# Graph block: clearing and low parts of the first pass moved to GpSimd, leftover keys moved to VectorE

**Profile.** One profiled execution on the slowest core, in us unless ns is written; L12 is line 12 of the kernel. 1 busy time (PEld: TensorE's weight loads), 2 busy tenths in 40 slices (PEclk: granted clock), 3 DMA queues, 4 the chain that ended last, 5 costly groups with the idle time before them and its releaser, 6 DMA issues.

```text
span 610.7 us, 14491 instructions
## 1 busy us (share of the span) xinstructions
PE 536.6 (88%) x4515; PEld 463.4 (76%) x4516; DVE 475.5 (78%) x1893; ACT 255.0 (42%) x694; POOL 412.2 (67%) x443
## 2 busy tenths in 40 slices
PE   2428998979999879999999899999997999999960
PEld 1425665658998768999999789999996999998850
DVE  6984887886567498888777888888889788788765
ACT  2963543325776524344434333333332444443331
POOL 6646777776777777777777777777777777750004
PEclk9668999997999999999999999999998999999995
DMA  9546678784555644444444444444444444440006
GB/s 240 141 135 183 177 203 260 212 253 126 155 156 164 187 135 128 131 129 131 132 132 133 132 129 138 141 134 132 133 130 130 133 131 132 132 116 17 2 1 210
DMA packets 58777, 87.30 MB, mean 143 GB/s; under 512 B 13310, under 2 KB 45581, under 8 KB 58702
## 3 DMA queue, kind: packets, MB, share of 16 engines
q0 software_dynamic: 18816, 51.41, 29.9%
q1 hardware_dynamic: 38864, 33.38, 18.4%
q10 hardware_dynamic: 1022, 1.59, 0.9%
HBM read 70.33 MB, written 16.00 MB: 141 GB/s over the span
## 4 chain that ended last, share of the span: by engine, by line
PE 73%; DVE 14%; ACT 4%; issue 3%; DMA 2%; DVEq 1%; POOL 1%; SPq 0%
PE bank L1541 14%; PE bank L1554 13%; PE bank L1522 13%; PE bank L1326 9%; PE bank L1390 5%; PE bank L1512 3%; PE bank L1474 3%; PE bank L1464 3%; PE bank L1304 2%; PE bank L1330 2%; PE bank L1398 2%; DVE node_w L1291 2%; ACT acc L602 1%; DVE acc L959 1%; DMA acc<-in_x 1%
## 5 line engine op out<-in xcount | busy, mean ns | idle before, releaser
L527 POOL DMA_INDIRECT rows<-table,src_t x392 | 376.7, 961 | 131.6 <-issue 103.0
L1326 PEld LDWEIGHTS bank<-onehot,rows 128*128 128x128 f16 x1568 | 87.0, 99 | 40.0 <-issue 30.7
L1326 PE MATMUL bank<-onehot,rows 128*128 128x96 f16 x1568 | 98.2, 207 | 15.5 <-DVE onehot L899 5.8
L912 DVE TENSOR_TENSOR acc<-bank,acc 128x192 f32 x196 | 69.1, 353 | 45.4 <-PE bank L1330 43.1
L1522 PE MATMUL bank<-node_w,acc 128*125 128x256 f32 x400 | 96.1, 383 | 0.0
L1541 PE MATMUL bank<-ctmp,node_w 128*128 128x125 f32 x800 | 95.6, 277 | 0.3
L1541 PEld LDWEIGHTS bank<-ctmp,node_w 128*128 128x128 f32 x800 | 91.4, 192 | 1.3 <-ACT ctmp L715 1.3
L1554 PE MATMUL bank<-node_w,work 128*125 128x256 f32 x400 | 90.9, 379 | 0.0
L899 DVE TENSOR_SCALAR onehot<-keyrow,key_t 128x96 f16<-128x96 f16 x392 | 83.0, 267 | 7.4 <-PE bank L1330 1.1
L1522 PEld LDWEIGHTS bank<-node_w,acc 128*125 128x125 f32 x400 | 73.2, 188 | 10.2
L1554 PEld LDWEIGHTS bank<-node_w,work 128*125 128x125 f32 x400 | 72.9, 188 | 9.9
(11 more groups left out here) (242 smaller groups left out, 786.5 us busy)
## 6 DMA issues: line engine op xcount, KB each, us to landing
rows<-table,src_t POOLq DMA_INDIRECT x392
xt_d<-acc SPq DMA_DIRECT2D x25, 125.0 KB
work<-xt_d SPq DMA_DIRECT2D x25, 125.0 KB
work<-xn_d SPq DMA_DIRECT2D x24, 128.0 KB
work<-base_d SPq DMA_DIRECT2D x24, 128.0 KB
xn_d<-acc SPq DMA_DIRECT2D x25, 112.0 KB
base_d<-work SPq DMA_DIRECT2D x25, 112.0 KB
out<-node_w SPq DMA_DIRECT2D x5, 560.0 KB
```

The source lines that it names most:

```text
L527: return pool.indirect_dma_start(into, None, table, bass.IndirectOffsetOnAxis(ap=idx, axis=0))
L912: dve.tensor_tensor(acc4[:, :, :, ds(col, NODES)], sums, acc4[:, :, :, ds(col, NODES)], ALU.add)
L1326: pe.matmul(bank[b][:, h * WIN:(h + 1) * WIN], rows_k[k][:, part * C + h * P:part * C + (h + 1) * P], hot_k[k], start=k == 0 and part == 0 ...
```

**Timings so far.**

| what | value |
|---|---|
| time, median of 3 | 612.42 us |
| the profiled execution's own time | 612.55 us |
| its span in the trace | 610.7 us |
| TensorE busy | 536.6 us (88%) |
| VectorE busy | 475.5 us (78%) |
| GpSimd busy | 412.2 us (67%) |
| ScalarE busy | 255.0 us (42%) |

**Reference program.**

```python
xn = layernorm(x)
x = x + gnn(xn) + mix(xn)        # mix: attention without softmax, summed over all nodes
x = x + ffn(layernorm(x))        # a gated half of the nodes gets the ffn
# gnn: for each relation r
#   msg = where(type == r, (xn @ rel_w[r])[src], 0)
#   out += segment_sum(msg, dst) / max(count, 1)
# h = tanh(u0) * a + xn * (1 - a)
```

**Change tried.**

- All clearing of the planes is on GpSimd: planes 0 to 4 ahead of the edges, 5 to 7 after the casts of the edges.
- VectorE inverts the first chunk's deviation before it takes the second chunk's statistics.
- The low parts of chunks 4 to 7 (13 of 25 tiles) are made by GpSimd; those of chunks 0 to 3 stay on VectorE.
- The six operations on keys outside their group move from GpSimd to VectorE, one in each of key steps 3 to 8, with the key and the base in place of the target.
- TensorE turns the sources and bases ahead of the bias, and the keys ahead of the split bias's turn.
- Each chunk's table store has a semaphore of its own; ScalarE waits for a chunk's store only at its first tile, and takes the query weights at key step 2 instead of before the stage.

```diff
@@ GpSimd
-            pool.memset(planes[:, 0:CLEARED, 0:LOW], 0.0).then_inc(acc_cleared, 1)
+            for first, end in ((0, 3), (3, 5)):
+                pool.memset(planes[:, first:end, 0:LOW], 0.0).then_inc(acc_cleared, 1)
...
             pool.sem_inc(keys_ready, 1)
+            pool.memset(planes[:, 5:2 * RELS, 0:LOW], 0.0).then_inc(acc_cleared, 1)
...
-            pool.tensor_scalar(tmp_g, key_f, -0.5, None, ALU.is_lt)
-            pool.tensor_scalar(out_g, key_f, WIN - 0.5, None, ALU.is_gt)
...
-            link(pool.tensor_scalar(left_f, left_f, -1e6, None, ALU.add))
-            pool.sem_inc(left_made, 1)
+            for i in range(CHUNKS[POOL_CHUNK][0], TILES):
+                pool.wait_ge(hi_done, i + 1)
+                pool.tensor_tensor(tab(i)[:TOK, C:2 * C], xs(i)[:TOK], tab(i)[:TOK, 0:C], ALU.subtract)\
+                    .then_inc(pool_lo_done, 1)
...
-            pool.wait_ge(table_stored, 16 * 2 * len(CHUNKS))
+            for c in range(len(CHUNKS)):
+                pool.wait_ge(table_stored[c], 16 * 2)
@@ ScalarE
-                if c + 1 < len(CHUNKS):
+                if 0 < c < len(CHUNKS) - 1:
                     deviation(c + 1)
                 normalize(c)
+                if c == 0:
+                    deviation(1)
...
-            act.wait_ge(table_stored, 16 * 2 * len(CHUNKS))
...
+                if i == 2:
+                    take_queries()
                 if i < TILES:
+                    if i in first_tiles:
+                        act.wait_ge(table_stored[first_tiles[i]], 16 * 2)
                     act.wait_ge(turned, i + 1)
@@ VectorE
-            dve.memset(planes[:, CLEARED:CLEARED + 2, 0:LOW], 0.0)
...
             take_stats(0)
+            invert_deviation(0)
+            take_stats(1)
             for c in range(len(CHUNKS)):
-                if c + 1 < len(CHUNKS):
+                if 0 < c < len(CHUNKS) - 1:
                     take_stats(c + 1)
-                if c == 0:
-                    dve.memset(planes[:, CLEARED + 2:2 * RELS, 0:LOW], 0.0).then_inc(rest_zeroed, 1)
-                invert_deviation(c)
                 if c > 0:
+                    invert_deviation(c)
+                if 0 < c <= POOL_CHUNK:
                     low_parts(c - 1)
...
-            low_parts(len(CHUNKS) - 1)
+            def left_keys(n):
+                if n == 0:
+                    dve.wait_ge(keys_made, 1)
+                    dve.tensor_scalar(base4_g[0:BLOCKS[0]], base_g[0:BLOCKS[0]], float(RELS), 1e6, ALU.mult, ALU.add)
+                    dve.tensor_scalar(tmp_g, key_f, -0.5, None, ALU.is_lt).then_inc(left_link, 1)
+                if n == 1:
+                    dve.tensor_scalar(out_g, key_f, WIN - 0.5, None, ALU.is_gt).then_inc(left_link, 1)
...                                            # n = 2 to 5: add, add, mult, add
             for i in range(TILES + 2):
                 kv_step(i)
+                if 3 <= i < 9:
+                    left_keys(i - 3)
@@ TensorE
+            pe.wait_ge(keys_ready, 1)
+            turn_edges(5, src_f).then_inc(prep_turned, 1)
+            pe.wait_ge(bases_ready, 1)
+            turn_columns(0, base_g).then_inc(prep_turned, 1)
             pe.wait_ge(wkv_ready, 1)             # then the bias's columns and their centering
...
+            pe.wait_ge(keys_made, 1)
+            turn_edges(6, key_f).then_inc(prep_turned, 1)
             pe.wait_ge(bias_split_done, 1)       # then the turn of the split bias
...
```

More of the change, by code:

```diff
@@ L46 @@
 PLANE_TILES = 4
-CLEARED = 3
 CHUNKS = ((0, 2), (2, 4), (4, 8), (8, 12), (12, 16), (16, 20), (20, 24), (24, 25))
 LEFT_AT = 14
+POOL_CHUNK = 4
 DVE_TILES = 15
@@ L238, in gps_block @@
         gthird = work[:, 1264:1266]
+        base4_g = work[:, 1266:1268]
         left_t = work[:, 1300:1300 + 2 * GROUPS].rearrange("p (s g) -> p s g", s=2)
@@ L300, in gps_block @@
             "pool_link dve_link act_link pool_consts keys_ready acc_cleared")
-        bases_ready, flags_ready, keys_made, rest_zeroed = sems("bases_ready flags_ready keys_made rest_zeroed")
+        bases_ready, flags_ready, keys_made = sems("bases_ready flags_ready keys_made")
         left_made, prep_turned, src_ready, rows_ready, keys_in_place, any_ready, rest_cleared = sems(
@@ L304, in gps_block @@
         x_loaded = [sem(f"x_loaded{c}") for c in range(len(CHUNKS))]
-        table_stored = sem("table_stored")
+        table_stored = [sem(f"table_stored{c}") for c in range(len(CHUNKS))]
         rows_stored = sem("rows_stored")
@@ L310, in gps_block @@
             "wkv_turned wkvt_ready wkv_centered centering_ready bias_turned bias_taken bias_split_done bias_parts_in")
-        xn_done, hi_done, lo_done, turned, xt_done = sems(
-            "xn_done hi_done lo_done turned xt_done")
+        xn_done, hi_done, lo_done, pool_lo_done, turned, xt_done, left_link = sems(
+            "xn_done hi_done lo_done pool_lo_done turned xt_done left_link")
         k_totalled, kv_done, squared, var_done, kstd_done, kstd_link, kvn_done, kv_summed, vrow_zero = sems(
@@ L391, in _ @@
             for c, (lo, hi) in enumerate(CHUNKS):
-                sp.wait_ge(lo_done, hi)
+                if c < POOL_CHUNK:
+                    sp.wait_ge(lo_done, hi)
+                else:
+                    sp.wait_ge(pool_lo_done, hi - CHUNKS[POOL_CHUNK][0])
                 for first, n in SPREAD:
                     sp.dma_start(table[lo * TOK:hi * TOK, :].rearrange("(t p) n -> p t n", p=TOK)[first:first + n],
-                                 rows_of(lo, hi)[first:first + n, :, C:2 * C].bitcast(f16)).then_inc(table_stored, 16)
+                                 rows_of(lo, hi)[first:first + n, :, C:2 * C].bitcast(f16)).then_inc(table_stored[c], 16)
             sp.wait_ge(wq_ready, 1)
@@ L645, in _, with take_queries @@
                     take_bases()
[L647 to L650, removed]
-            act.wait_ge(table_stored, 16 * 2 * len(CHUNKS))
+            def take_queries():
+                for a in range(2):
+                    last = act.activation(wq[:, a, :].rearrange("p (h j) -> p h j", h=HEADS),
+                                          wqkv[:, a, :].rearrange("p (h t j) -> p h t j", h=HEADS, t=3)[:, :, 0, :], ACT.Copy)
+                last.then_inc(wq_ready, 1)
+            first_tiles = {lo: c for c, (lo, hi) in enumerate(CHUNKS)}
             def kv_step(i):
                 s = i - 1
+                if i == 2:
+                    take_queries()
                 if i < TILES:
+                    if i in first_tiles:
+                        act.wait_ge(table_stored[first_tiles[i]], 16 * 2)
                     act.wait_ge(turned, i + 1)
@@ L890, in _ @@
                     take_keys()
-            low_parts(len(CHUNKS) - 1)
+            def left_keys(n):
+                wide = [BLOCKS[0], 2, GROUP]
+                if n == 0:
[4 more added lines that the diff above has]
+                    dve.tensor_scalar(out_g, key_f, WIN - 0.5, None, ALU.is_gt).then_inc(left_link, 1)
+                if n == 2:
+                    dve.wait_ge(left_link, 1)
+                    dve.tensor_tensor(left_f, key_f, base4_g[0:BLOCKS[0]].rearrange("p (b o) -> p b o", o=1).broadcast_to(wide),
+                                      ALU.add).then_inc(left_link, 1)
+                if n == 3:
+                    dve.wait_ge(left_link, 2)
+                    dve.tensor_tensor(tmp_g, tmp_g, out_g, ALU.add).then_inc(left_link, 1)
+                if n == 4:
+                    dve.wait_ge(left_link, 4)
+                    dve.tensor_tensor(left_f, left_f, tmp_g, ALU.mult).then_inc(left_link, 1)
+                if n == 5:
+                    dve.wait_ge(left_link, 5)
+                    dve.tensor_scalar(left_f, left_f, -1e6, None, ALU.add).then_inc(left_made, 1)
             def hot(g, slots):
@@ L971, in _ @@
             dve.wait_ge(rows_ready, 1)
-            dve.wait_ge(acc_cleared, 1)
-            dve.wait_ge(rest_zeroed, 1)
+            dve.wait_ge(acc_cleared, 3)
             hot(0, [slot_of(0, 0), slot_of(0, 1)])
@@ L1365, in _ @@
             last.then_inc(bias_turned, 1)
[L1366 to L1371, removed]
             def kv_step(i):
```

**Forecast.** After the first pass GpSimd's 392 gathers, one every 1.27 us, were taken to pace the kernel. 612.4 less 2.3 for the earlier gathers and a few tenths gave 609.8 us, range 606.8 to 612.4.

**Effect.** Run time stayed within half a per cent, down by 0.37%.

The kernel is faster by a little: 610.88 us (median of 9 runs, 608.65 to 612.12) against 613.07 us for the kernel before in the same comparison (median of 9, 611.93 to 614.88). The ratio is 0.9963, with a 95% interval of 0.9946 to 0.9980. That is 2.2 us by the medians, and 1.2 to 3.3 us by the interval.

A forecast was written before the change was run, and what follows sets the result against it.

The forecast's parts named there:

- clearing on GpSimd and the first deviation inverted at once: In the first pass: ScalarE begins to normalise about 8.4, some 5.4 us earlier; 3 us reach the last rounding.
- ScalarE's wait of 3.86 us for the sources: Ahead of the first gather: ScalarE, the busy engine there, stands 3.86 us before it takes the sources.
- First gather: At the end of the first pass: the gathers start about 2.3 us earlier than 47.81 us.
- 3 less 0.8: First pass: 3 us earlier at the last rounding, about 0.8 given back by low parts on GpSimd.
- GpSimd's low parts: End of the table: 0.5 to 0.7 us each against VectorE's 0.42, five behind the last rounding, giving back about 0.8.
- The step from the start to the end: Gathers to kernel end: an earlier first gather moves the end by nearly as much, unless the key stage stops the gathers.
- a few tenths: Further gain subtracted from the time besides the 2.3 us; the key stage was to start some 4 us earlier.
- Six operations on VectorE: Key stage: six 99x512 operations, estimated 3.5 us; VectorE has idle time there, 15.9 and 13.7 us in waits.

**Why the prediction was right about the time and wrong about its cause.**

It forecast 609.8 us, some 2.6 below the kernel before, within 606.8 to 612.4. The kernel took 610.88 us, 2.2 below the 613.07 of before in the same comparison.

- **The main cause, which the prediction missed.** GpSimd's eight 99x512 operations on keys outside their group no longer run in the first pass, beside VectorE's small operations on the way to the table. The prediction put the earlier start of the gathers down to clearing on GpSimd and the first deviation inverted at once: ScalarE would begin to normalise 5.4 us sooner, and 3 us of that would reach the last rounding. ScalarE did begin 5.40 us sooner, but VectorE then stood until 13.19 us for the third chunk of the input, only 0.57 us sooner than it had taken that chunk before, and at the fifth chunk ScalarE was 0.60 us ahead. The gain came right behind that, where VectorE splits a bias into parts and makes the shifts for the next chunk: three operations of 0.16 to 0.17 us had taken 1.24, 1.11 and 1.05 us, each until the GpSimd operation beside it ended. Without them ScalarE is 3.95 us ahead at the sixth chunk. Putting just the key operations back on GpSimd, in a kernel with all low parts on VectorE, moved the first gather from 44.55 to 47.60 us and the time from 611.29 to 613.71 us, so without this move the gain is gone. Taking just them off GpSimd in the kernel before moved the first gather from 47.81 to 44.48 us, but the time only from 612.83 to 612.21, which isn't clear of noise; that this move alone makes the kernel faster isn't shown.
- **Why an operation of 0.16 us waits so long.** The 128x6 subtraction ends 0.03 us after the GpSimd operation that started 0.06 us ahead of it, and the other two end within 0.03 us of theirs. The Trainium skill, page "SBUF — State Buffer", section "Who interferes with whom", says that a VectorE instruction with two SBUF inputs, or one in a two-port mode such as a cast can enter, and a GpSimd instruction that reads SBUF exclude each other, so that whoever comes second waits for the whole of the first. The trace agrees with that rule in these three. The timeline of the kernel before showed the overlap of GpSimd's operations and VectorE's split, but the prediction took the split as fixed.
- **ScalarE's wait of 3.86 us for the sources was named as something that holds ScalarE up.** It was not on the path: the next normalising, at 35.77 us, waited for VectorE's shifts. With the sources still turned late (a wait of 1.40 us), moving the key operations alone brought the start to 44.48 us.
- **First gather: 2.3 us sooner forecast, 2.69 measured, and that is luck in part.** The forecast's own terms, 3 less 0.8, give 2.2. The lead at the last rounding was 3.94 us for the 3 forecast, and from another source. GpSimd's low parts, estimated at 0.5 to 0.7 us each, took 0.64 and gave back 0.73 us for the 0.8 forecast. Another 0.52 us, for which the forecast had no term, went between the last low part and the first gather. With all low parts back on VectorE the gathers started 0.57 us sooner still, at 44.55 us: moving the low parts brings nothing to the start.
- **The step from the start to the end failed.** The prediction let the end move by nearly as much as the first gather, as long as the key stage doesn't make the gathers stop. It does, and did so in the kernel before: three waits for sums at the end of the key stage took 2.96 us there and take 5.30 us now. The gathers still led by 2.51 us ahead of these waits and by 0.18 behind them; the lead was 0.6 us at the last gather and 1.2 at the end of the span. So behind the key stage it is TensorE's lead that counts, and not the head start of the gathers. The medians lie 2.2 us apart, so other executions keep more of it; how much an execution keeps was not settled.
- **Where TensorE's lead went.** The key stage was forecast to start 4 us sooner and to bring a few tenths; its first product came 7.4 us sooner (40.05 for 47.47). But key step 2 (there is one step per tile of nodes) needs gathered rows, so TensorE stood 3.87 us, its granted clock fell (0.66 on average from 50 to 55 us, with the lower level, 0.50 or 1.2 GHz, from 52 to 54), and step 2's products took 3.13 us instead of 1.88. The lead of 2.92 us at the first sums was 1.57 at the next and 1.63 at the last key step. With ScalarE made to wait for all stores, as before the change, the products took 1.88 us at a clock of 1.00 and the lead at the last key step was 1.85; the time of 610.64 us can't be told from the whole change's 610.88, so the early start of the key stage isn't shown to bring anything. The larger loss, 1.45 us, came behind the last key step: the granted clock falls to its lower level there in both kernels, and after the change it was 0.82 from 130 to 135 us against 1.00 before, though TensorE was busy for 2.96 and 3.00 us of these five; one group of products there takes 3.51 us instead of 2.88. What makes it fall earlier is open.
- **Six operations on VectorE: estimated 3.5 us, mostly in idle time.** They took 3.3 us (three of 0.42 and three of 0.68). They cost 0.36 us of lead by key step 9, and nothing by the end of the stage.

**What to carry to other kernels.**

Before an operation is counted as "other engine, so free", look at what VectorE and GpSimd do in the same microseconds: a small VectorE operation that takes six to eight times its usual time (1.05 to 1.24 us for 0.16 here) and ends with a GpSimd operation is a wait, and it stands in the trace as busy time. Compare the same line's duration in two places of the trace. And a head start is worth only what the next stage lets through: follow the lead from event to event (start, first sums, end of the stage, last gather). Here the gathers' 2.69 us were cut to 0.18 by waits that the trace of the kernel before had already shown.

**What the runs showed that was not expected.**

- The interference goes both ways: VectorE's key operations beside GpSimd's low parts, in a run that put them ahead of the key stage, stretched five of those from 3.18 to 4.58 us.
- GpSimd clears as fast as VectorE: 128x3252 elements took 2.81 us on the one and 2.77 on the other.
- Executions of one kernel spread over 3.5 us for the changed kernel (608.65 to 612.12) and 6.4 us for the key operations alone (609.8 to 616.19), wider than the effect that was studied. Timelines up to the first gather repeat far better: the three held-up operations took 1.24, 1.11 and 1.04 us in the run with the key operations put back, and 1.24, 1.11 and 1.05 in the kernel before.
